# A fused attention and router kernel: second half's tiles in eighths through five buffers, statistics two tiles ahead, router in nine steps, query tiles in another order

**Trace summary.** One profiled execution on the slowest core, in us unless ns is written; L12 is line 12 of the kernel. 1 busy time (PEld: TensorE's weight loads), 2 busy tenths in 40 slices (PEclk: granted clock), 3 DMA queues, 4 the chain that ended last, 5 costly groups with the idle time before them and its releaser, 6 DMA issues.

```text
span 3307.7 us, 69133 instructions; the slowest of 8 cores (3269.2 to 3307.7 us)
## 1 busy us (share of the span) xinstructions
PE 2970.1 (90%) x25536; PEld 2097.4 (63%) x25536; DVE 1659.5 (50%) x2145; ACT 1479.5 (45%) x2477; POOL 59.4 (2%) x116
## 2 busy tenths in 40 slices
PE   3789999999878788888988999999999988999999
PEld 3445555555457677777555656655555654888888
DVE  4266665666311111111388898989989891111111
ACT  3256666666401010000177888888888882000000
POOL 0000000000000000000000000000000000000000
PEclk7799999999998999899999999999999999999999
DMA  8122222222385665666312112121211214565663
GB/s 228 48 46 52 42 49 52 53 51 42 58 172 142 156 159 160 160 164 156 83 27 39 28 28 38 27 40 27 39 28 29 38 27 93 125 150 136 145 147 101
DMA packets 96113, 279.88 MB, mean 85 GB/s; under 512 B 10800, under 2 KB 76592, under 8 KB 76592
## 3 DMA queue, kind: packets, MB, share of 16 engines
q0 software_dynamic: 16016, 155.76, 25.7%
q1 hardware_dynamic: 42912, 86.13, 8.4%
q10 hardware_dynamic: 36864, 33.57, 3.0%
HBM read 397.61 MB, written 33.55 MB: 130 GB/s over the span
## 4 chain that ended last, share of the span: by engine, by line
PE 71%; DMA 10%; ACT 6%; issue 6%; DVE 5%; ACTq 1%; SPq 0%; DVEq 0%; POOLq 0%
PE psQ L493 25%; PE psS L574 20%; DMA wr<-x 7%; PE psV L544 7%; PE psS L509 6%; PE psT L518 5%; ACT R L792 3%; PE psS L577 2%; PE psV L493 2%; PE psV L452 1%; DVE QC L707 1%; ACT R L816 1%; ACT wr L774 1%; DMA out<-wr 1%; ACT R L804 1%
## 5 line engine op out<-in xcount | busy, mean ns | idle before, releaser
L493 PE MATMUL psQ<-xnT,wr 128*128 128x512 bf16 x4480 | 1054.1, 379 | 53.5 <-DVE QC L707 31.7
L574 PE MATMUL psS<-R,QC 128*128 128x256 bf16 x8192 | 958.5, 276 | 33.2 <-DVE wr L744 30.3
L574 PEld LDWEIGHTS psS<-R,QC 128*128 128x128 bf16 x8192 | 810.8, 99 | 138.6 <-issue 35.7
L731 DVE SCALAR_TENSOR_TENSOR R<-difsb,psS 128x1024 f32<-128x1024 f32 (+7 forms) x768 | 673.1, 904 | 302.7 <-PE psS L509 295.0
L493 PEld LDWEIGHTS psQ<-xnT,wr 128*128 128x128 bf16 x4480 | 413.5, 98 | 485.4 <-issue 75.7
L792 ACT COPY R<-psT 128x1024 bf16<-128x1024 bf16 (+7 forms) x768 | 563.9, 771 | 324.5 <-PE psT L518 324.3
L736 DVE TENSOR_REDUCE att<-R 128x1 f32<-128x128 f32 (+15 forms) x512 | 658.6, 1286 | 54.2 <-DVE R L731 1.8
L744 DVE TENSOR_TENSOR wr<-psS,wr 128x256 f32<-128x256 f32 x256 | 106.4, 424 | 992.6 <-PE psS L577 460.9
L804 ACT ACTIVATE R<-R,att 128x128 bf16<-128x128 f32 (+15 forms) x342 | 417.2, 1220 | 95.2 <-DVE att L736 95.2
L544 PEld LDWEIGHTS psV<-vS,R 128*128 128x128 bf16 x4352 | 271.9, 98 | 224.8 <-issue 167.8
L544 PE MATMUL psV<-vS,R 128*128 128x128 bf16 x4352 | 328.1, 220 | 87.0 <-ACT R L792 84.4
(11 more groups left out here) (73 smaller groups left out, 1041.1 us busy)
## 6 DMA issues: line engine op xcount, KB each, us to landing
wr<-wblk POOLq DMA_DIRECT2D x74, 1024.0 KB, 9.1
R<-wo POOLq DMA_DIRECT2D x32, 2304.0 KB, 16.7
wr<-x SPq DMA_DIRECT2D x256, 128.0 KB, 5.1
xnT<-x SPq DMA_DIRECT2D x32, 1024.0 KB, 6.6
out<-wr ACTq DMA_DIRECT2D x256, 128.0 KB, 3.8
QC<-x SPq DMA_DIRECT2D x8, 2048.0 KB, 16.1
difsb<-dif SPq DMA_DIRECT2D x2, 1088.0 KB, 9.9
R<-wvr POOLq DMA_DIRECT2D x1, 1152.0 KB, 19.3
```

Source lines behind the costliest of these rows:

```text
L493: mm = E.matmul(bank_of(g)[:, :], wslot[b % 2][:, kk, :], xn4[:, half * 4:half * 4 + 4, kk, :], start=(kk == 0), stop=(kk == NK - 1))
L574: E.matmul(ps, qc3[:, k, t * 128:(t + 1) * 128], wo_slot[f % 2][:, k, :], start=(k == 0), stop=False)
L731: E.scalar_tensor_tensor(sp[u % 2][:, off:off + w], dif[:, at:at + w], SLOPES[i // NT], psS[:, o:o + w], ALU.mult, ALU.add).then_inc(v_s, 1)
```

**Timings so far.**

- median of 3 runs: 3314.39 us (3305.23 to 3415.35)
- profiled execution: 3309.32 us, span of its slowest core 3307.7 us
- PE busy: 2970.1 us, 90%
- DVE busy: 1659.5 us, 50%
- ACT busy: 1479.5 us, 45%
- mean granted TensorE clock, core 5: 0.967
- chain that ended last: PE 71%, DMA 10%, ACT 6%, issue 6%, DVE 5%
- x for the addition, 128 KB (`wr<-x`, x256): 5.1 us to landing, median
- halves of the second chunk's tiles, 1024 KB (`xnT<-x`, x32): 6.6 us to landing, median

**Computes.**

```python
xn = layernorm(x)                                  # x: (8, 2048, 4096), fp32
# attention: 32 heads of 128, one shared key/value head, ALiBi bias, causal
q = xn @ Wq; k, v = split(xn @ Wkv)
scores = q @ k.T * scale + slope[h] * (kpos - qpos)     # masked where kpos > qpos
a = softmax(scores) @ v @ Wo
# gated low-rank experts: 64 experts of rank 8, top 16 by router
s = (xn @ Wq_w.T) @ keys.T
gate = softmax over the 16 largest of s, 0 elsewhere    # (b, s, 64)
f = ((xn @ A_w.T) * repeat(gate, 8)) @ B_w.T * 2
out = x + a + f
```

**Change tried.** Four things. (1) Second chunk's tiles come in eighths of 512 columns (256 KB) through a ring of five buffers, four in the old `xh` and one in `gT2`; a tile takes 14 output steps, loads are issued in one step, read three steps later, and each load waits only for the reader of the eighth five before it; the transposes begin once two eighths are normalized. (2) In the first chunk's preparation the statistics of tile t+2 stand behind tile t's transposes and tile t+1's normalizing, where those of tile t+1 stood ahead of tile t's transposes; groups 0 and 1 of the projection are put in as halves among tiles 4 to 7. (3) The router's work, in steps at units 10 to 24, is cut into nine steps per half, one each eight units from unit 18 on. (4) A head's query tiles are taken in the order 1, 7, 0, 6, 2, 5, 3, 4 in place of 0 to 7.

```diff
--- before.py
+++ after.py
@@ -32,10 +32,15 @@
 LAG = 3
 
 
+
+
+TILES = [1, 7, 0, 6, 2, 5, 3, 4]
+
+
 def blocks_of(u):
 
     c, i = divmod(u, UNITS)
-    return c * NT + i % NT + 1
+    return c * NT + TILES[i % NT] + 1
 
 
 
@@ -46,9 +51,9 @@
 NB = 37
 LAST_GROUP = [[max(i for i, g in enumerate(gs) if g[0] == b) for b in range(NB)]
               for gs in GROUPS]
-ROUTER = {10: ("rq", 0), 11: ("rc", 0), 12: ("r1", 0), 13: ("r2", 0), 14: ("r3", 0),
-          16: ("rg", 0), 18: ("rq", 1), 19: ("rc", 1), 20: ("r1", 1), 21: ("r2", 1),
-          22: ("r3", 1), 24: ("rg", 1)}
+
+STEPS = ["rq", "rc", "r1", "r2", "r3", "r4", "r5", "r6", "rg"]
+ROUTER = {18 + 8 * (9 * hf + n): (kind, hf) for hf in range(2) for n, kind in enumerate(STEPS)}
 
 
 def schedule():
@@ -117,10 +122,8 @@
 
     for t in range(NT):
         ev.append(("ld", t))
-    ev += [("st", 0), ("rs", 0), ("lb", 0), ("ap", 0)]
+    ev += [("st", 0), ("rs", 0), ("lb", 0), ("ap", 0), ("st", 1), ("rs", 1)]
     for t in range(NT):
-        if t + 1 < NT:
-            ev += [("st", t + 1), ("rs", t + 1)]
         turn(t, 0)
         turn(t, 1)
         if t + 1 < NT:
@@ -129,37 +132,44 @@
         turn(t, 3)
         if t + 1 < NT:
             ev.append(("ap", t + 1))
+        if t + 2 < NT:
+            ev += [("st", t + 2), ("rs", t + 2)]
         ev.append(("vr", t))
-        if t in (4, 5):
-            group(0, t - 4)
+        if t >= 4:
+            group(0, (t - 4) // 2, t % 2 * 16, t % 2 * 16 + 16)
     group(0, 2)
     group(0, 3)
     attention(0)
     experts(0)
 
+    steps = {}
+    for m in range(128):
+        t, j = NT + m // 16, m % 16
+        at = m * 7 // 8
+        steps.setdefault(at, []).append(("h", m))
+        if j < 8:
+            steps.setdefault(at + 3, []).append(("sh", m))
+        else:
+            steps.setdefault(at + 3, []).append(("aph", m))
+        if j == 7:
+            steps.setdefault(at + 3, []).append(("rs", t))
+            steps.setdefault(at + 4, []).append(("lb", t))
+        if j >= 8 and j % 2 and t < 15:
+            steps.setdefault(at + 4, []).append(("tb", t, (j - 9) // 2))
+        if j == 15 and t < 15:
+            steps.setdefault(at + 5, []).append(("vr", t))
+
+    for b in range(4):
+        steps.setdefault(115 + b, []).append(("tb", 15, b))
+    steps.setdefault(119, []).append(("vr", 15))
+    first = ["lb", "sh", "rs", "aph", "tb", "vr", "h"]
     for o in range(128):
         ev.append(("out", o))
-        k, s = divmod(o, 15)
-        t = NT + k
-        if t < 2 * NT:
-            if s == 0:
-                if k == 0:
-                    ev.append(("h", t, 0))
-                ev += [("sh", t, 0), ("h", t, 1)]
-            elif s == 3:
-                ev += [("sh", t, 1), ("rs", t), ("h", t, 2)]
-            elif s == 4:
-                ev.append(("lb", t))
-            elif s == 6:
-                ev += [("aph", t, 0), ("h", t, 3)]
-            elif s == 9:
-                ev.append(("aph", t, 1))
-                if t + 1 < 2 * NT:
-                    ev.append(("h", t + 1, 0))
-            elif 10 <= s < 14:
-                turn(t, s - 10)
-            elif s == 14:
-                ev.append(("vr", t))
+        for what in sorted(steps.get(o, []), key=lambda w: first.index(w[0])):
+            if what[0] == "tb":
+                turn(*what[1:])
+            else:
+                ev.append(what)
     for k in range(4):
         group(1, k)
     attention(1)
@@ -225,7 +235,15 @@
     wvr = [R[:, 0:2304].bitcast(BF16).rearrange("p (k n) -> p k n", n=VR),
            dif[:, 0:2304].bitcast(BF16).rearrange("p (k n) -> p k n", n=VR)]
     norm0 = [QC[:, 1024:5120], R[:, 2304:4352].bitcast(BF16)]
-    xh = xnT[:, 7 * 4096:8 * 4096].bitcast(F32)
+
+    xh = [xnT[:, 7 * 4096 + 1024 * i:7 * 4096 + 1024 * (i + 1)].bitcast(F32) for i in range(4)]
+    xh.append(gT2[:, :].bitcast(F32))
+
+    def after_eighth(m):
+
+        k, j = divmod(m, 16)
+        return (v_sh, 8 * k + j + 1) if j < 8 else (a_xh, 8 * k + j - 7)
+
 
     def stage(t):
         o = (8 + 8 * (t % 3)) * CH
@@ -271,7 +289,7 @@
     d_cst = sem("d_cst")
     d_wvr = sem("d_wvr")
     d_x = [sem("d_x0"), sem("d_x1"), sem("d_x2")]
-    d_h = sem("d_h")
+    d_h = [sem("d_h0"), sem("d_h1"), sem("d_h2"), sem("d_h3"), sem("d_h4")]
     d_w = [sem("d_w0"), sem("d_w1")]
     d_dif = sem("d_dif")
     d_sel = sem("d_sel")
@@ -355,18 +373,15 @@
                 if t == NT - 1:
                     E.dma_start(out=dif[:, 0:S + 128], in_=ddif).then_inc(d_dif, 16)
             elif e[0] == "h":
-                _, t, j = e
-                if j in (1, 2):
-                    E.wait_ge(v_sh, 2 * (t - NT) + j)
-                elif j == 3:
-                    E.wait_ge(a_xh, 2 * (t - NT) + 1)
-                elif t == NT:
+                m = e[1]
+                t, j = NT + m // 16, m % 16
+                if m < 5:
                     E.wait_ge(p_q, NG)
                 else:
-                    E.wait_ge(a_xh, 2 * (t - NT))
-                E.dma_start(out=xh, in_=dx[t * 128:(t + 1) * 128,
-                                             (j % 2) * 2048:(j % 2 + 1) * 2048]
-                            ).then_inc(d_h, 16)
+                    E.wait_ge(*after_eighth(m - 5))
+                E.dma_start(out=xh[m % 5], in_=dx[t * 128:(t + 1) * 128,
+                                                  (j % 8) * 512:(j % 8 + 1) * 512]
+                            ).then_inc(d_h[m % 5], 16)
             elif e[0] == "out":
                 o = e[1]
                 f, t = divmod(o % 128, NT)
@@ -428,8 +443,8 @@
                 _, n, t, b = e
                 if b == 0 and t < NT:
                     E.wait_ge(a_xn, t + 1)
-                elif b == 0:
-                    E.wait_ge(a_xh, 2 * (t - NT) + 2)
+                elif t >= NT:
+                    E.wait_ge(a_xh, 8 * (t - NT) + 2 * b + 2)
                 if n >= 2:
                     E.wait_ge(*taker[n - 2])
                 src = normed(t)
@@ -498,7 +513,8 @@
             elif e[0] == "S":
                 _, n, u, off, w = e
                 c, i = divmod(u, UNITS)
-                h, qt = divmod(i, NT)
+                h = i // NT
+                qt = TILES[i % NT]
                 if off == 0:
                     E.wait_ge(v_q, c * NG + GROUPS[c].index((1 + h, qt // 4)) + 1)
                 if n >= 2:
@@ -584,7 +600,7 @@
         E.memset(c_eps, 1.0e-5).then_inc(v_eps, 1)
         for e in order:
             if e[0] in ("st", "sh"):
-                t = e[1]
+                t = e[1] if e[0] == "st" else NT + e[1] // 16
                 st = stats(t)
                 if e[0] == "st":
                     E.wait_ge(d_x[t % 3], 16 * (t // 3 + 1))
@@ -594,15 +610,13 @@
                     op.then_inc(v_own, 1)
                     own += 1
                 else:
-                    hf = e[2]
-                    E.wait_ge(d_h, 16 * (4 * (t - NT) + hf + 1))
-                    for j in range(4):
-                        o = 24 * hf + 6 * j
-                        op = E.bn_stats(st[:, o:o + 6], xh[:, j * 512:(j + 1) * 512])
-                    op.then_inc(v_sh, 1)
-                    if hf == 0:
+                    m = e[1]
+                    j = m % 16
+                    E.wait_ge(d_h[m % 5], 16 * (m // 5 + 1))
+                    E.bn_stats(st[:, 6 * j:6 * j + 6], xh[m % 5]).then_inc(v_sh, 1)
+                    if j < 7:
                         continue
-                    E.wait_ge(v_sh, 2 * (t - NT) + 2)
+                    E.wait_ge(v_sh, 8 * (t - NT) + 8)
                 E.wait_ge(v_own, own)
                 if t >= 2:
                     E.wait_ge(a_rstd, t - 1)
@@ -614,13 +628,15 @@
                 if 2 <= t < NT + 2:
                     E.wait_ge(a_xn, min(t - 1, NT))
                 else:
-                    E.wait_ge(a_xh, max(0, 2 * (t - 1 - NT)))
+                    E.wait_ge(a_xh, max(0, 8 * (t - 1 - NT)))
                 E.scalar_tensor_tensor(c_lb[t % 2], mv[t % 2][:, 0:1], -1.0, c_rstd[t % 2],
                                        ALU.mult, ALU.mult).then_inc(v_lb, 1)
             elif e[0] == "tb":
                 _, n, t, b = e
                 if taker[n][0] is v_t:
                     E.wait_ge(p_t, n + 1)
+                    if t == 15:
+                        E.wait_ge(a_xh, 64)
                     E.tensor_copy(xn4[:, t % NT, b * 8:b * 8 + 8, :].rearrange("p k n -> p (k n)"),
                                   psTb[n % 2][:, 0:1024]).then_inc(v_t, 1)
             elif e[0] == "vr":
@@ -647,17 +663,19 @@
                     op = E.max(r_m8a[:, j, :], r_s[:, j, :])
                 op.then_inc(v_own, 1)
                 own += 1
+            elif e[0] == "r2":
                 E.wait_ge(v_own, own)
                 for j in range(4):
                     op = E.match_replace(r_s2[:, j, :], r_m8a[:, j, :], r_s[:, j, :], -1.0e30)
                 op.then_inc(v_own, 1)
                 own += 1
+            elif e[0] == "r3":
```

(22 more changed lines are left out.)

**Outcome.** Run time went down by 3.9%.

The changed kernel takes 0.961 of the time before (95% interval 0.9575 to 0.9644): 3181.88 us in its profiled execution against 3309.32. Executions in which one die ran at a lower clock (up to 3591.6 us) are left out of that ratio; they lift the plain median of four to 3375.86 us, which says nothing of the change.

A forecast was written before the change was run, and what follows sets the result against it. TensorE was taken to bound the kernel nearly everywhere (90% busy), so its idle time counts. Gains of 108 + 27 + 45 + 8 = 188 us lead from 3314 to 3126 us; predicted 3128 us, between 3080 and 3195.

The forecast's parts named there:

- First output steps: First chunk's output steps: five buffers and smaller pieces take most of TensorE's waiting away and keep the clock up; 108 us gained.
- a floor of 541: First chunk's output steps: 508 us for the same 128 steps alone plus about 33 us of short matmuls could take 541 us.
- 25 us for loads that come late: First chunk's output steps: allowance of 25 us left in the stage for late loads after the change.
- 33 us for the short matmuls: First chunk's output steps: 507 short matmuls of transposes and value products, estimated at about 33 us at full clock.
- The queue held by the one buffer: First chunk's output steps: TensorE waits 60.9 us for a tile normalized through one buffer; VectorE itself waits on the held queue.
- The way to a slower kernel: First chunk's output steps: x landing in 10 us, not 5.1, grows the stage by some 95 us; kernel about 3330 us.
- First preparation: First chunk's preparation: statistics behind the transposed tile's copy give about 10 us per tile for about 14; 27 us gained.
- Second attention: Second chunk's attention: wide and narrow units even out, with VectorE's own load, 0.90, limiting what is left; 45 us gained.
- First attention: First chunk's attention: bound by TensorE in every unit, so nothing gained.
- Router: Router's steps spread out: 8 us gained.

**Why the prediction was wrong: a late piece of x is not cured by more buffers for the tiles.**

The forecast was 3128 us between 3080 and 3195, from a sum of gains of 188 us; the gain was 127 us (3307.7 to 3180.3 us of span, ratio 0.961). The profiled execution's 3181.88 us lies inside that range, near its slow end, but not by the way that was forecast. One term of the sum was mis-sized by 75 us, more than the whole gap of 61, and what the other stages gained beyond their terms hid a part of it. (The sum itself gives 3126, and its first term comes to 107, not 108; neither matters.)

**What made the kernel faster.** The gain is spread over four stages: 28.2 us in the first preparation, 18.9 in the first attention, 32.7 in the first output steps, 47.6 in the second attention. With the query tiles alone put back in order 0 to 7 the two attention stages took 13.3 and 37.0 us longer, so the alternation of wide and narrow tiles is the largest single cause, 50 of the 127 us.

**First output steps: 108 us foreseen, 32.7 measured.** The term was the stage's 673 us less a floor of 541 without any waiting, less 25 us for loads that come late. The floor was sound: with fourteen of the sixteen weight loads left out the stage took 533.9 us, with no idle time and the clock at 1.00. Its estimate of 33 us for the short matmuls was somewhat high: the stage then took 27.8 us more than the second chunk's 506.1. The step that failed is the reading that TensorE's 60.9 us of waiting for a normalized tile came from the one buffer of the tile, and that five buffers would leave 25 us of late loads and a clock that stays up. With five buffers that same wait was 63.2 us, TensorE was idle for 83.6 us in all, and its clock was 0.93 where it had been 0.92.

What holds TensorE in the changed kernel is another transfer. Beside 13 of the stage's 14 weight loads of 2304 KB, the 128 KB piece of x for an addition lands late, and VectorE's addition waits 10.3 to 16.7 us for it. ScalarE waits for that addition, because its program stores each sum before it normalizes on. TensorE's transposes are placed one output step behind the normalizing, so TensorE stops: ten of its stops, 75.5 of the 83.6 us, follow such a wait. Without the weight reloads the 640.9 us became 533.9; with the eighths cut to 16 rows, an eighth of their bytes, the stage still took 610.1.

The queue held by the one buffer, which the prediction blamed, was real, but it came on top. In the kernel before:

```profile
1383.95 0.42 DVE L744 TENSOR_TENSOR wr<-psS,wr 128x256 f32<-128x256 f32 x1 [11.79 <-DMA wr<-x]
...
1387.17 0.33 SPq L367 DMA_DIRECT2D xnT<-x  x1
1387.59 2.54 SPq L378 DMA_DIRECT2D wr<-x  x3
...
1393.81 1.09 DVE L744 TENSOR_TENSOR wr<-psS,wr 128x256 f32<-128x256 f32 x3 [9.44 <-DMA wr<-x]
...
1398.15 1.01 PE L438 MATMUL psT<-identsb,wr 128*128 128x128 bf16 x8 [9.39 <-ACT wr L774]
```

The first addition waited 11.79 us for an x that landed beside a weight load. The half tile of 1387.17 waited for ScalarE, the next pieces of x behind it were issued 16.3 us after the first of their buffers came free, and VectorE stood a second time, 9.44 us, with no weight load under way. Second waits of that length are gone after the change, and VectorE's waits for x fell from 393.6 us to 252.4. The first kind stayed, and the trace before showed it: 19.7 us at once. The prediction read TensorE's waits alone and the median time of landing, 5.1 us; the longest landing in that stage was 21.3 us, and it is the long ones that come once per weight load that count.

How much of each long wait is still SyncE's queue stays open. A piece of x is issued some 5 us after its buffer came free, because the load of an eighth stands ahead of it in the program and waits for its reader, and in 11 of the 13 cases that puts it behind a weight load that it would have preceded. A kernel with x issued ahead of the eighths, or with the stores on another queue than ScalarE's, was not run.

**Why the second chunk's output steps never stall beside the same loads.** There a piece of x also took up to 16.5 us to land, yet TensorE was idle for 3 of 506 us. Two things differ. Each piece is issued 0.1 us after its buffer came free, so that VectorE stood at most 9.6 us at once, 15 times, by the trace for the store of an earlier sum:

```profile
2912.56 0.96 DVE L763 TENSOR_TENSOR wr<-psS,wr 128x256 f32<-128x256 f32 x2 [9.60 <-DMA out<-wr]
```

And TensorE has four accumulators (areas for finished sums that VectorE has yet to take) in front of VectorE, by an estimate from its steps of 3.93 us about 12 us of work, and nothing else ties it to the other engines. In the first output steps the transposes and value products do. With only these moved three and six steps later (two and five for the last tile), all transfers unchanged, TensorE's idle time fell from 83.6 to 34 us and the stage to 580.0 us, while VectorE's waits for x rose from 252.4 to 377.0 us, the longest to 18.1. So the stop comes from the distance between ScalarE's work and TensorE's that takes it, and not from the bytes moved or from VectorE's waiting as such. Whether three steps are the best distance was not tried. What that kernel still loses, 46 us over 533.9, is the part of each wait that the accumulators do not cover (34.0 us), and 12 us of the same matmuls at a clock of 0.98.

On the queues, the Trainium skill, page "DMA: Bandwidth & Descriptors", section "Issuing engines are not separate DMA queues", states that transfers started by ScalarE, SyncE or GpSimd run on the same 16 DMA engines and interleave there. The trace agrees in that one queue's load holds up the other's: x comes from SyncE's queue, the weights from GpSimd's, and x's landing goes from a median of 4.8 us to as much as 20.0 beside a weight load.

**The way to a slower kernel** was looked for in the middle of the distribution: with the eighths on the same queue, x landing in 10 us as a rule in place of 5.1. In fact its median in this stage fell, from 6.2 us to 4.8.

**First preparation: 27 us foreseen, 28.2 measured.** Moving the statistics behind the normalizing took TensorE's wait for the transposed tile's copy from about 4.8 us to 0.5 to 0.65, except on tiles whose own x came late, with waits of up to 5.0 us left. That is not the whole of the 28.2 us: TensorE's waits for that copy fell by 18.6 us in the stage, from 31.8 to 13.2, and its idle time by 17.6. The other 10.6 us are its matmuls, in 74.9 us in place of 85.5, at a granted clock of 0.90 in place of 0.77, which the forecast had not counted. That the total comes so near to 27 is in part luck.

**Second attention: 45 us foreseen, 37.0 by the order of the tiles, 47.6 in all.** In the run with the old order TensorE waited 56.3 us for ScalarE's copies ahead of the product with V, in the changed kernel 29.0. The mechanism fits the forecast: VectorE, busy 0.86 of the stage, takes 4.6 us for its two passes over the widest unit and 2.8 over the narrowest, where TensorE started the units just before the widest 3.7 and 3.9 us apart.

**First attention: nothing foreseen, 18.9 measured,** of which the order of the tiles is 13.3. The forecast took it as bound by TensorE in every unit; TensorE was idle for 49.6 of 769.0 us there and for 36.6 of 750.1 after.

**Router: 8 us foreseen.** 16.2 us of the attention stages' gain are left when the order of the tiles is taken off, 5.6 in the first chunk and 10.6 in the second. That they come from the router's work in nine steps is argued, not shown.

**What to carry to other kernels.**

When TensorE waits for work that other engines prepare, follow the wait through each engine's program order to its first cause, and read the longest landing of a transfer, not only its median; more buffers for one transfer do not cure another that is late. Look also at what stands ahead of a load in its queue's program, and at stores that stand ahead of other work. Work that TensorE takes from a chain of other engines belongs some steps behind that chain: here three steps more (six for the value product), in front of four accumulators, were worth 61 us of a stage of 641, and more bytes per microsecond went through the same DMA engines. Where two engines are both near full and their costs grow differently with a tile's width, alternate wide and narrow tiles: here 50 of the 127 us.

**What the runs showed of the hardware.**

A 128 KB transfer on one queue took a median of 4.8 us and up to 20.0 us in the stretch where fourteen 2304 KB transfers, with a median of 17.0 us, ran on another queue; with those left out the median was 3.2. The longest then was 19.8, at the start of the stretch, beside a 2304 KB transfer that was kept.

Idle TensorE costs more than the idle time. After a stop of 6.55 us the next 32 matmuls took 4.64 us, after one of 10.78 us 5.38 us, against 3.66 in a run of them, and the stage's 5120 matmuls took 557.3 us at a granted clock of 0.93 and 533.6 at 1.00. Every stop of more than 3 us in that stage showed it, though not in proportion: after 4.94 us idle the 32 matmuls took 6.19 us, after 9.92 us 4.58. The Trainium skill, page "TensorE: Matmul & The Clock Gate", section "HAM oscillation — how this bites in real kernels", describes the same loss for a kernel whose TensorE waits for a transfer in every step of its loop; the trace agrees.
